# Graph network of four layers on one core: head factors spread by DMA, softmax reciprocals turned instead of multiplied out, high halves first, last sum on VectorE

## What was changed

- `spread` leaves TensorE and ScalarE: SyncE writes r of the eight heads to DRAM and reads each row back, broadcast to 128 partitions. Heads 4 to 7 are read once the first 16 steps of `weights2` are done.
- `factors` no longer splits r in two halves.
- `out0`: GpSimd repeats each reciprocal 32 times (`repeat`), and TensorE turns the result in 4 products instead of 16.
- `three` multiplies what needs the late halves last, and waits for them chunk by chunk.
- `store`: VectorE does both parts of the sum, in two halves of 512 columns; ScalarE and GpSimd drop out of it, and each half is stored by its own DMA. The scale 0.8 moves into the values.
- The order of the steps of a round is new.

```diff
+            def spread(b, s, h):                               # SyncE
+                c, g = h // G, h % G
+                if h == 0:
+                    sp.wait_ge(r_ok.sem, r_ok.at(b, 1))
+                    if later(b, 1):
+                        sp.wait_ge(w2_ok.sem, w2_ok.at(b - 1, C * NT))
+                        for ok in r_all_ok:
+                            sp.wait_ge(ok.sem, ok.at(b - 1, 16 * C))
+                    sp.dma_start(r_dram[:, :], r_min[0:H, :]).then_inc(r_out.sem, 16)
+                    sp.wait_ge(r_out.sem, r_out.at(b, 16))
+                if h == G:
+                    sp.wait_ge(w2_ok.sem, w2_ok.at(b, NT))
+                sp.dma_start(r_all[:, g, :], r_dram[h:h + 1, :].broadcast_to([P, N])).then_inc(r_all_ok[g].sem, 16)
...
+            def repeat(b, s, c):                               # GpSimd
+                if c or later(b, 1):
+                    pool.wait_ge(rden_psum.sem, rden_psum.at(b, c))
+                pool.wait_ge(A.rd.sem, A.rd.at(b, c + 1))
+                cols = slice(c * G * NT, (c + 1) * G * NT)
+                pool.tensor_copy(rden_rep[:, :, :], rden[:, cols].rearrange("p (x o) -> p x o", o=1)
+                                 .broadcast_to([P, G * NT, DK])).then_inc(rden_rep_ok.sem, 1)
...
-            def store(b, s, k):                                # GpSimd
-                pool.wait_ge(y3_ok.sem, y3_ok.at(b, 1))
-                pool.tensor_tensor(x_mid[s][:, :, :], x_mid[s][:, :, :], B.y[:, :, :], ALU.add).then_inc(final_ok.sem, 1)
-                pool.wait_ge(final_ok.sem, final_ok.at(b, 1))
-                pool.dma_start(out_dram[b], x_mid[s][:, :, :]).then_inc(stored.sem, 16)
+            def store(b, s, half):
+                tiles = slice(2 * half, 2 * half + 2)
+                pool.wait_ge(final_ok.sem, final_ok.at(b, half + 1))
+                pool.dma_start(out_dram[b, :, tiles, :], x_mid[s][:, tiles, :]).then_inc(stored.sem, 16)
...
+            def three(psum, lhs, rhs, late, hi_in=None, lo_in=None):
+                for c in range(C):
+                    (lh, ll), (rh, rl) = lhs[c], rhs[c]
+                    if hi_in:
+                        hi_in(c)
+                    pe.matmul(psum, lh, rh, start=c == 0, stop=False)
+                    pe.matmul(psum, lh if late == "lhs" else ll, rl if late == "lhs" else rh, start=False, stop=False)
+                for c in range(C):
+                    (lh, ll), (rh, rl) = lhs[c], rhs[c]
+                    if lo_in:
+                        lo_in(c)
+                    mm = pe.matmul(psum, ll if late == "lhs" else lh, rh if late == "lhs" else rl,
+                                   start=False, stop=c == C - 1)
                 return mm
...
                 for t in range(NT):                            # out0 on TensorE
-                    for g in range(G):
-                        col = (c * NT + t) * G + g
-                        mm = pe.matmul(bank_of(("out0", c))[DK * g:DK * (g + 1), t * P:(t + 1) * P],
-                                       rden[:, col:col + 1].broadcast_to([P, DK]), ident[:, :], start=True, stop=True)
+                    mm = pe.transpose(bank_of(("out0", c))[:, t * P:(t + 1) * P],
+                                      rden_rep[:, t * G:(t + 1) * G, :].rearrange("p g d -> p (g d)"), ident[:, :])
...
-                pe.matmul(B.pair[:, (h % 2) * N:(h % 2 + 1) * N], pick[:, h, :], r_split[:, :],
-                          start=True, stop=True).then_inc(r_psum.sem, 1)
...
-                act.activation(r_all[:, h % G, :], B.pair[:, (h % 2) * N:(h % 2 + 1) * N], ACT.Copy).then_inc(r_all_ok.sem, 1)
...
-                act.activation(B.y[:, :, :].rearrange("p t d -> p (t d)"), B.pair[:, :], ACT.Relu,
-                               scale=1 - SLOPE).then_inc(y3_ok.sem, 1)
...
-                dve.tensor_scalar(r_split[0:DK, :], rgf[0:DK, :], 1.0, None, ALU.min).then_inc(r_hi.sem, 1)
-                dve.wait_ge(r_hi.sem, r_hi.at(b, 1))
-                dve.scalar_tensor_tensor(out=r_split[DK:2 * DK, :], in0=rgf[0:DK, :], scalar=1.0,
-                                         in1=r_split[0:DK, :].bitcast(F32), op0=ALU.min,
-                                         op1=ALU.subtract).then_inc(r_ok.sem, 1)
+                if later(b, 1):
+                    dve.wait_ge(r_out.sem, r_out.at(b - 1, 16))
+                dve.tensor_scalar(r_min[:, :], rgf[0:DK, :], 1.0, None, ALU.min).then_inc(r_ok.sem, 1)
...
+            def slope(b, s, half):                             # VectorE
+                x, o = half_of(s, half)
+                dve.wait_ge(o3_psum.sem, o3_psum.at(b, half + 1))
+                dve.scalar_tensor_tensor(out=x, in0=o, scalar=SLOPE / (1 - SLOPE), in1=x,
                                          op0=ALU.mult, op1=ALU.add).then_inc(slope_part.sem, 1)
+            def store(b, s, half):
+                x, o = half_of(s, half)
+                dve.wait_ge(slope_part.sem, slope_part.at(b, half + 1))
+                dve.scalar_tensor_tensor(out=x, in0=o, scalar=0.0, in1=x,
+                                         op0=ALU.max, op1=ALU.add).then_inc(final_ok.sem, 1)
```

The order of VectorE around the two changed inputs of `weights2`, and at the end of a round:

```diff
-        A.score0.12 B.weights2.0 B.weights2.1 A.score0.13 A.score0.14 B.weights2.2 A.score0.15 B.weights2.3
+        A.score0.5 B.sums2.0 B.factors.0 A.score0.6 A.score0.7 A.score0.8 A.score0.9 A.score0.10 B.weights2.0
...
-        A.score0.22 A.score0.23 B.weights2.14 B.weights2.15 A.score0.24 A.halve0.0 A.score0.25 A.score0.26
-        A.score0.27 A.score0.28 A.score0.29 B.weights2.16 B.weights2.17 B.weights2.18 B.weights2.19 B.weights2.20
+        B.weights2.13 B.weights2.14 B.weights2.15 A.score0.23 A.score0.24 A.score0.25 A.halve0.0 A.score0.26
+        A.score0.27 B.weights2.16 B.weights2.17 A.score0.28 B.weights2.18 B.weights2.19 B.weights2.20 A.score0.29
...
-        B.masks_next.1 A.pv1.0 A.elu1.0 B.masks_next.2 B.masks_next.3 B.store.0
+        B.values3.3 A.pv1.0 B.masks_next.2 B.masks_next.3 A.elu1.0 B.slope.0 B.slope.1 B.store.0 B.store.1
```

More of the change, by code:

```diff
@@ L34 @@
 STACK_REST = 16 * (4 - SP_QUARTERS) * G
-CONSTS = 11
+CONSTS = 9
 QK_AFTER = 2
@@ L84 @@
     "PE": """
[L85 to L94, removed]
@@ L95 @@
-        B.pv2.13 B.pv2.14 B.pv2.15 A.turn_norm.1 B.out2.1 A.h1.0 A.proj1.0 A.proj1.1 A.score1.0 A.score1.1
-        A.score1.2 B.turn_norm.1 A.turn.32 A.score1.3 B.v3.0 A.turn.33 A.turn_norm_next.0 B.sums3.0 A.turn.34
+        A.v.0 A.score0.0 A.score0.1 A.qk.2 A.qk.3 A.score0.2 A.score0.3 B.turn_norm.0 A.turn.0 A.score0.4 A.turn.1
+        B.sums2.0 A.score0.5 B.v2.0 B.factors.0 A.turn.2 A.score0.6 A.turn.3 A.score0.7 A.pv0.0 A.turn.4 A.score0.8
+        A.turn.5 A.score0.9 A.turn.6 A.score0.10 A.turn.7 A.score0.11 A.turn.8 A.score0.12 A.pv0.1 A.turn.9
@@ new lines @@
+        A.score0.13 A.turn.10 A.score0.14 B.pv2.0 A.turn.11 A.score0.15 A.turn.12 B.pv2.1 A.score0.16 A.turn.13
+        A.score0.17 A.pv0.2 A.turn.14 A.score0.18 A.turn.15 B.pv2.2 A.score0.19 A.turn.16 A.score0.20 B.pv2.3
+        A.turn.17 A.score0.21 A.turn.18 A.out0.0 A.score0.22 A.turn.19 A.pv0.3 A.score0.23 A.turn.20 A.score0.24
+        B.pv2.4 A.turn.21 A.score0.25 A.turn.22 B.pv2.5 A.score0.26 A.turn.23 A.score0.27 A.pv0.4 B.pv2.6 A.turn.24
+        A.score0.28 A.turn.25 B.pv2.7 A.score0.29 A.turn.26 A.score0.30 A.pv0.5 A.turn.27 A.score0.31 A.turn.28
@@ L97 @@
+        B.pv2.8 B.pv2.9 A.turn.29 A.turn.30 A.turn.31 A.out0.1 A.pv0.6 A.pv0.7 B.pv2.10 B.pv2.11 A.wo.0 B.out2.0
+        B.pv2.12 B.pv2.13 B.pv2.14 B.pv2.15 A.turn_norm.1 B.out2.1 A.h1.0 A.proj1.0 A.proj1.1 A.score1.0 A.score1.1
+        A.score1.2 A.turn.32 B.turn_norm.1 A.score1.3 A.turn.33 B.v3.0 A.turn_norm_next.0 A.turn.34 B.sums3.0
         A.qk_next.0 A.qk_next.1 A.turn.35 B.masks_next.0 B.masks_next.1 A.pv1.0 B.masks_next.2 B.masks_next.3
@@ L115 @@
+        B.edge_sums3.1 A.turn_norm_next.0 B.edge_sums3.2 B.edge_sums3.3 B.edges3.0 A.qk_next.0 A.qk_next.1
+        B.edges3.1 B.edges3.2 B.edges3.3 B.masks_next.0 B.masks_next.1 B.values3.0 B.values3.1 B.values3.2
+        B.values3.3 A.pv1.0 B.masks_next.2 B.masks_next.3 A.elu1.0 B.slope.0 B.slope.1 B.store.0 B.store.1
     """,
     "ACT": """
-        A.v.0 A.exp.0 A.qk.2 A.qk.3 A.exp.1 A.exp.2 A.turn.0 A.exp.3 A.turn.1 B.turn_norm.0 A.turn.2 A.exp.4
-        A.turn.3 A.exp.5 A.turn.4 A.exp.6 A.exp.7 B.factors.0 A.turn.5 A.exp.8 A.turn.6 A.exp.9 B.spread.0 A.turn.7
@@ L119 @@
[L119 to L127, removed]
+        A.v.0 A.exp.0 A.qk.2 A.qk.3 A.exp.1 A.exp.2 B.turn_norm.0 A.turn.0 A.exp.3 A.turn.1 A.exp.4 B.factors.0
+        A.turn.2 A.turn.3 A.exp.5 A.exp.6 A.exp.7 A.turn.4 A.turn.5 A.exp.8 A.turn.6 A.turn.7 A.exp.9 A.turn.8
@@ new lines @@
+        A.exp.10 A.exp.11 A.turn.9 A.exp.12 A.turn.10 A.exp.13 A.turn.11 A.turn.12 A.exp.14 A.turn.13 A.exp.15
+        A.exp.16 A.exp.17 A.turn.14 A.turn.15 A.exp.18 A.turn.16 A.exp.19 A.turn.17 A.turn.18 A.out0.0 A.exp.20
+        A.turn.19 A.exp.21 A.turn.20 A.exp.22 A.turn.21 A.exp.23 A.turn.22 A.halve0.0 A.turn.23 A.exp.24 A.exp.25
```

(51 more changed lines are left out.)

127 lines of the change are left out of this document (50 added, 77 removed).

## What the kernel has to compute

```python
h = jnp.maximum(_layernorm(x), 0.0);  x = x + L0(h, adj)   # 8 heads, softmax(q k / sqrt(32)), masked; relu(out) @ Wo
h = jnp.maximum(_layernorm(x), 0.0);  x = x + L1(h, adj)   # scores (h W attn) h, softmax, elu
h = jnp.maximum(_layernorm(x), 0.0);  x = x + L2(h, adj)   # 8 heads, e = leaky_relu(s_i + s_j), softmax, elu
h = jnp.maximum(_layernorm(x), 0.0);  x = x + L3(h, adj)   # e = leaky(s_i + s_j), softmax over axis 1, leaky(att @ h W)
# L2, per head:  s_i = h.a1, s_j = h.a2;  out_i = sum_j alpha_ij h_j;  leaky slope 0.2
# L3:            out = where(o >= 0, o, 0.2 * o)
```

## Where the time went without the edit

| | value |
|---|---|
| time, median of 3 | 2006.99 us (2006.55 to 2007.7) |
| profiled execution: its own time | 2004.65 us |
| its span, granted clock (mean) | 2002.9 us, 0.972 |
| busy: PE, DVE, ACT, POOL | 1755.4 us (88%), 1560.4 us (78%), 1167.9 us (58%), 314.6 us (16%) |
| chain that ended last, by engine | PE 49%, DVE 28%, ACT 15%, issue 5% |
| `spread`: product on PE (L703), 128 times | 452 ns mean, 57.6 us busy |
| `spread`: copy on ACT (L834), 128 times | 604 ns mean, 75.3 us busy |
| `out0`: products on PE (L619), 1024 times | 34.2 us busy |
| `factors`: first and second part of r on DVE (L1088, L1090), in one graph | 0.42 us and 0.68 us |
| `store`: DVE (L1164), ACT (L859), POOL (L429), in one graph | 1.22 us, 1.03 us, 2.38 us |
| `weights2` on DVE (L1110), one of 512 | 741 ns |
| load of 512 KB of the adjacency, issue to landing | 4.7 us |
| stacking DMAs of 64 KB, issue to landing | 2.0 to 2.5 us |

### Profiler output for the unedited kernel

The page is one execution under the profiler, slowest core; times in us unless marked ns, Lnnn a source line. Parts: engine busy times, 40 slices in busy tenths (PEclk is TensorE's granted clock), DMA queues, the critical chain, the costliest instruction groups (busy, mean ns, idle before and its releaser), DMA issues.

```text
span 2002.9 us, 40126 instructions
## 1 busy us (share of the span) xinstructions
PE 1755.4 (88%) x15328; PEld 1307.8 (65%) x15328; DVE 1560.4 (78%) x3721; ACT 1167.9 (58%) x2531; POOL 314.6 (16%) x415
## 2 busy tenths in 40 slices
PE   2678999898989989898998989899898999999863
PEld 2456676766767676676757667675766767676733
DVE  5346878788887878888787888878888887888763
ACT  0545658485655748465674946567494756658312
POOL 1101030211202011111202121120202112030010
PEclk7889999999999999999999999999999999999976
DMA  2303030221303022131302112130212203021000
GB/s 86 85 32 85 22 90 18 74 54 33 96 25 93 17 69 54 40 88 33 89 29 54 54 53 76 33 95 23 65 42 59 69 33 95 23 79 29 1 11 11
DMA packets 67582, 106.05 MB, mean 53 GB/s; under 512 B 17856, under 2 KB 28224, under 8 KB 67392
## 3 DMA queue, kind: packets, MB, share of 16 engines
q1 hardware_dynamic: 56896, 78.30, 14.5%
q0 software_dynamic: 10496, 25.18, 4.3%
HBM read 27.92 MB, written 8.39 MB: 18 GB/s over the span
## 4 chain that ended last, share of the span: by engine, by line
PE 49%; DVE 28%; ACT 15%; issue 5%; POOL 1%; SPq 1%; DMA 0%; DVEq 0%; ACTq 0%
PE A_ring L585 8%; PE A_ring L455 7%; PE B_bank L720 6%; PE A_ring L650 6%; PE B_pair L650 6%; DVE B_probsT L1110 6%; DVE probs L982 5%; ACT probs L787 4%; PE A_sums L603 4%; PE A_ring L565 3%; ACT A_probsT L794 3%; PE B_pair L455 3%; PE B_bank L455 2%; ACT B_probsT L849 2%; DVE qk_lo L972 2%
## 5 line engine op out<-in xcount | busy, mean ns | idle before, releaser
L787 ACT ACTIVATE probs<-probs,neg_max 128x512 f32<-128x512 f32 x576 | 417.0, 729 | 120.5 <-DVE neg_max L982 118.4
L982 DVE CUSTOM_DVE_ANT_0 probs<-A_ring,mask 128x512 f32<-128x512 f32 x576 | 387.1, 686 | 103.2 <-PE A_ring L565 86.3
L585 PE MATMUL A_ring<-ident,probs 128*128 128x128 f32 x2304 | 348.2, 276 | 30.0 <-DVE qk_lo L972 13.9
L794 ACT ACTIVATE A_probsT<-A_ring 128x512 f32<-128x512 f32 x576 | 338.4, 601 | 58.5 <-PE A_ring L585 56.4
L585 PEld LDWEIGHTS A_ring<-ident,probs 128*128 128x128 f32 x2304 | 260.5, 140 | 160.8 <-ACT probs L787 94.1
L1110 DVE SCALAR_TENSOR_TENSOR B_probsT<-r_all,gf,adjT 128x512 f32<-128x512 f32 x512 | 352.3, 741 | 6.4 <-ACT r_all L834 4.6
L565 PE MATMUL A_ring<-k_stack,q_stack 128*128 128x512 f32 x512 | 237.0, 469 | 29.2 <-ACT A_val L782 11.7
L424 POOL TENSOR_SCALAR adjT<-adjT 128x2048 bf16<-128x2048 bf16 x16 | 30.4, 1899 | 841.3 <-DVE B_probsT L1110 841.3
L565 PEld LDWEIGHTS A_ring<-k_stack,q_stack 128*128 128x128 f32 x512 | 95.5, 189 | 75.7 <-issue 33.1
L720 PE MATMUL B_bank<-B_probsT,B_val 128*32 128x512 f32 x1024 | 136.2, 604 | 4.5 <-DVE B_probsT L1110 3.2
L720 PE MATMUL B_bank<-B_probsT,gf 128*32 128x512 f32 x1024 | 134.9, 599 | 0.0
(11 more groups left out here) (200 smaller groups left out, 3628.7 us busy)
## 6 DMA issues: line engine op xcount, KB each, us to landing
adj_in<-in_adj SPq DMA_DIRECT2D x32, 512.0 KB, 4.7
q_stack<-qk_hi SPq DMA_DIRECT2D x256, 64.0 KB, 2.5
k_stack<-qk_hi SPq DMA_DIRECT2D x256, 64.0 KB, 2.0
x_in<-in_x SPq DMA_DIRECT2D x16, 512.0 KB, 4.0
q_stack<-qk_lo POOLq DMA_DIRECT2D x128, 64.0 KB, 2.3
k_stack<-qk_lo POOLq DMA_DIRECT2D x128, 64.0 KB, 2.4
q_stack<-qk_lo SPq DMA_DIRECT2D x128, 64.0 KB, 2.0
k_stack<-qk_lo SPq DMA_DIRECT2D x128, 64.0 KB, 2.0
```

Source lines behind the costliest of these rows:

```text
L585: mm = pe.transpose(bank[:, m * P:(m + 1) * P], probs[:, k % RING, m * P:(m + 1) * P], ident[:, :])
L787: act.activation(probs[:, k % RING, :], probs[:, k % RING, :], ACT.Exp, scale=-1.0, bias=neg_max[:, k:k + 1], accum_out=den[:, k:k + 1]).t ...
L794: act.activation(A.probsT[:, slot, :], bank, ACT.Copy).then_inc(kept.sem, 1)
L982: dve.tensor_tensor_reduce(out=probs[:, k % RING, :], in0=bank, in1=mask[s][:, t, :], scale=1.0, scalar=3e38, op0=ALU.add, op1=ALU.min, ac ...
```

## Forecast, written ahead of the run

The prediction took TensorE as the bound, with VectorE next. It counted 5.0 us a round, kept 4.0 us, or 60 us in all: 2007 - 60 + 2.5, about 1950 us, between 1920 and 1984 us.

## Timing with the edit

New time over old: 0.9621, so faster.

The changed kernel takes 1930.28 us (median of 4, 1926.72 to 1931.15) against 2006.77 us; the ratio is 0.9621, with a 95% interval of 0.9607 to 0.9635, so it is faster by 3.8%. The profiled execution has a span of 1929.3 us at a mean granted clock of 0.975. TensorE (PE) is busy 1720.0 us (1755.4 before), VectorE (DVE) 1538.4 (1560.4), ScalarE (ACT) 1091.3 (1167.9).

A forecast was written before the change was run, and what follows sets the result against it.

The forecast's parts named there:

- What bounds the kernel: Near the end of layer 0: TensorE bounds, busy 25.67 of 26.00 us; eight spreading products removed count 1.8 us a round.
- ScalarE's copies as slack: Stretch around 1002 us: eight ScalarE copies of 0.60 us each are relieved, counted as slack, so no gain.
- High halves first: Products of split operands: high halves hide part of low-half waits, some 0.3 us at five places, 1.5 us a round.
- The last sum: Turn of the round: 1.6 us back from a small VectorE step, 0.85 us added; 2.5 us saved at the end.
- The reciprocals of layer 0 by 4 turns instead of 16 products: Two steps of out0 on TensorE: about 0.50 us instead of 1.01 us each, 1.0 us a round.
- The new order: Order of steps in a round: the prediction's sum had no term for it.
- The way to slower: Broadcasts of r: late every round, 7.4 us lost against 5.0 us gained, time 2043 us; slower given 0.07.
- Four fifths of 5.0 us kept: Whole round: each relief meets the next bound, VectorE, so 4.0 us a round stays, 60 us in all.
- 2.5 us more for the ends: Last graph, running alone: two open DRAM round trips cost about 5 us, against 2.5 us saved in the last sum.

## Looking back

### Why the time fell as forecast, and which steps of the forecast were off

The forecast was 1950 us, from 1920 to 1984 us; the time is 1930.28 us against 2006.77 us. Direction and range held. That the round came out near the sum (5.0 us counted, 4.55 us measured) is in part luck: the terms were off both ways, and the largest of them, the new order, was not in the sum. "Head factors" below are the row factors r of layer 2, which are spread to 128 partitions; "scores" are the 32 score products of layer 0 in a round. Step by step:

1. **What bounds the kernel.** The forecast took TensorE as the bound, so that work taken from it would shorten the round nearly in full. This step failed in size. With eight products of 128x512 a round put back on TensorE and nothing else, the kernel took 1941.75 us, 13 us more: 0.8 us a round where 1.8 us was counted. The added products are busy 50.3 us by themselves; as they overlap their neighbours, TensorE's busy time rose by 21.9 us, and as some of that filled waits, the time rose by 13 us. By the Trainium skill, "Perfetto Trace Analysis", section "Identifying the Most-Contended Engine", the busy share of matmuls is no good measure of how near TensorE is to its limit; the run agrees, with 13 us of time for 50.3 us of added products.

2. **ScalarE's copies as slack.** The forecast set the eight copies of 0.5 to 0.6 us a round, which brought the head factors from PSUM to SBUF, to nothing. This step failed. With the whole spread put back (products, copies, VectorE's second step of r) the kernel took 1977.31 us, 50 us more, of which the products alone make 13. The other 37 us, 2.3 us a round, are the copies, the VectorE step and the handshakes (the waits by which these engines hand a head on to each other); four copies of 0.49 to 0.50 us stand in the chain of waits within 6 us. VectorE's step is 0.68 us in a graph, at most 11 us in all, so most of the rest is the copies or their handshakes; they were not taken apart further.

3. **High halves first: 1.5 us a round.** The products of split operands now multiply what needs the late low half last. The count was right for the order it was argued from: put alone into the kernel before, this part brings 29 us, 1.8 us a round. In the changed kernel it is worth 82 us: with it undone the kernel took 2009.49 us. TensorE's waits for low halves are 19.1 us with it and 86.8 us without (56.5 us in the kernel before). About 16 of the 82 us are not waiting but the clock: with this part undone TensorE's granted clock stands at 1.2 instead of 2.4 GHz for 3.4 us in 11 rounds, shortly after its wait of 1.86 us in layer 1, and such a round takes about 1.5 us longer than one without (116.3 against 114.8 us). The forecast had no such term.

4. **The last sum: 0.75 us a round and 2.5 us at the end.** Right in mechanism, too small in size for the new order: with ScalarE's and GpSimd's part of layer 3's last sum put back the kernel took 1955.39 us, 27 us more. A VectorE step of four columns that takes 0.17 us lasted 1.79 us there and ended with GpSimd's sum, within 0.03 us, and TensorE's third score waited 1.65 us behind it. By the Trainium skill, "SBUF — State Buffer", section "SBUF: two separate sides", VectorE and GpSimd share a pair of ports that one instruction holds whole, and a VectorE instruction that needs the pair, as a `tensor_scalar` in a two-port mode does, blocks until GpSimd's is done; the trace agrees, with 1.79 us against 0.17 us, though it does not show the mode. In the kernel before the small step was as long, but TensorE's scores waited only 2.4 us in all behind it (23.2 us here). In the old order the start of a round is as long with the new last sum as with the old one (16.9 us up to the ninth score in both), so there this part shortens no round. At the very end, from the last product to the end of the span, 1.4 us were saved (11.1 us before, 9.7 us after), where 2.5 us was counted.

5. **The reciprocals of layer 0 by 4 turns instead of 16 products: 1.0 us a round.** Right within the uncertainty: with the 16 products put back the kernel took 1941.75 us, 12 us more, 0.8 us a round.

6. **The new order: nothing counted.** This was the largest omission. The new order put alone on the old operations costs 82 us (2085.68 us), and the new operations in the old order take 2057.14 us, slower than the kernel before. Put back singly, the four operations cost 0.0853 of the old time together (50 + 82 + 27 + 12 = 171 us). Between the new order alone (1.0410 of the old time) and the changed kernel (0.9621) lie 158 us. So in the new order the single gains add up but for 13 us, and the order takes back about 82.

7. **The way to slower: r late in every round.** The forecast feared 2043 us. In the new order it does not happen: VectorE waits 7.4 us in all for r, 5.6 of it in the last graph. In the old order it does: with the stacking of the second half of k ahead of the broadcasts VectorE waits 73.7 us for r and the kernel takes 2058.37 us; with the stacking behind the first four of them TensorE waits 59.5 us at its scores and it takes 2057.14 us. The new order has `factors` three scores earlier in VectorE's list and the first weights two earlier. Two steps of the fear failed. Its price for the second four heads was too high: of four broadcasts of 256 KB in flight together each landed 3.8 us after its issue (median), all four within 5.7 us of the first issue (median), not 9.4 us, and the first weights need only the first of them. And it left out the queue, which is what makes r late in the old order: with SyncE's stacking DMAs ahead, r was written 4.9 us after it was ready (median), against 0.6 us in the changed kernel.

8. **Four fifths of 5.0 us kept, 15 rounds, and 2.5 us more for the ends.** The round shortened by 4.55 us, 68.2 us in 15, where 60 us was kept. The last stretch, from the last graph's layer 0 sum on, became 5.8 us shorter instead of 2.5 us longer. The wait for r there is 5.6 us against 2.1 us for ScalarE's copies before, 3.5 us more where 5 us was counted. The gain lies elsewhere in that stretch: from layer 1's last sum to layer 2's values it takes 19.8 us instead of 25.1 us, for which the forecast counted nothing there.

The main cause, stated outright: TensorE no longer stands waiting for low halves (56.5 us of such waits in the kernel before, 19.1 us after, and 86.8 us in the new order without the reordered products, where undoing them costs 82 us of time), and the head factors no longer go through ScalarE (with VectorE's second step and the handshakes 37 of the 50 us that the spread costs when put back). Both stand in an order that by itself costs 82 us, but brings r out early enough to travel through DRAM. In the round of the changed kernel the stretch from the 9th to the 32nd score is 5.3 us shorter (33.4 against 38.7 us; with the spread put back 36.7 us), the one from layer 0's sum to the next graph's values 2.6 us shorter (47.4 against 50.0 us; with the high halves first alone 48.4 us), and the start of the round up to the ninth score 2.3 us longer. No single part accounts for the 77 us.

Why the order alone costs 82 us is shown in part: the largest loss lies between the start of a round and the ninth score (21.7 us against 17.1 us), where TensorE's scores wait 23.1 us in all for VectorE instead of 2.4 us. With the last sum changed that wait is 0.5 us, and with the high halves first the waits for low halves are short, so much of the order's cost is what the other parts remove again.

One rival was not run: high halves first, the new last sum and the 4 turns in the old order, with the head factors still spread by TensorE and ScalarE. The first of these alone brought 29 us there. If the other two brought there what they bring in the new order (27 and 12 us), the kernel would take about 1936 us, an estimate from those three runs, and the DMA and the new order would earn next to nothing. If the last sum brings nothing there, as the equal starts of the round suggest (16.9 us with the old and with the new sum), the estimate is about 1963 us, and they earn some 30 us. Which it is was not measured.

### What to carry to other kernels

Before counting a product off TensorE as gain, ask what the product overlaps: here a product with 0.40 us of busy time and 0.23 us in the chain was worth 0.10 us. Do not count work on a less busy engine as free without looking at the chain: the copies on ScalarE, busy 58% of the time, together with their handshakes and one VectorE step were worth 37 us. Look for the operands that arrive last and multiply them last, with a wait for each; that was the largest term. A static order and the operations have to be judged together, as what one part is worth depends on the other: high halves first brought 29 us in the old order and 82 us in the new, the new order alone made this kernel 4.1% slower, the new operations in the old order 2.6% slower, and both together 3.8% faster. Where a variant makes TensorE wait more, look at its granted clock in the same stretch before putting the whole difference down to the waits.

### What the runs showed of the hardware that was not expected

- In the changed kernel without its high halves first, the granted TensorE clock fell to 1.2 GHz for 3.4 us in 11 of 14 rounds, shortly after a wait of 1.86 us, and such a round took about 1.5 us longer; three rounds with a like wait (1.85 us in one) kept 2.4 GHz.
- Four broadcasts of 256 KB, issued from one queue 0.4 to 0.5 us apart, landed 3.8 us after their issue (median), all four within 5.7 us of the first issue (median of 32 sets), beside 4.4 us for one load of 512 KB.
- Eight TensorE products of 128x512 added to each round cost 0.10 us of time each, a quarter of their busy time of 0.40 us.
- Sixteen products with a broadcast column for weights (32 records in the trace, 1.01 us) and the four turns in their place (0.63 us) differ by 0.4 us only: a quarter of the products was not a quarter of the time.
